# A new final stage with the token weights in PSUM and one comparison per tile, and separate buffers for two of the first unit's C products

**Profiler page.** One profiled execution on the slowest core, in us unless ns is written; L12 is line 12 of the kernel. 1 busy time (PEld: TensorE's weight loads), 2 busy tenths in 40 slices (PEclk: granted clock), 3 DMA queues, 4 the chain that ended last, 5 costly groups with the idle time before them and its releaser, 6 DMA issues.

```text
span 277.1 us, 3258 instructions; the slowest of 8 cores (266.7 to 277.1 us)
## 1 busy us (share of the span) xinstructions
PE 237.5 (86%) x967; PEld 84.4 (30%) x967; DVE 197.7 (71%) x277; ACT 147.7 (53%) x243; POOL 168.1 (61%) x118
## 2 busy tenths in 40 slices
PE   6789998976999488999899989999999998497890
PEld 2344223321222222333233323332333323143350
DVE  2445677685158853898999989997989987028473
ACT  1445342437752459949944893469333553345550
POOL 1200299690129997849796989786995999402001
PEclk9599999979999979999999999999999999559595
DMA  5998131200110100120112021202001200000002
GB/s 146 247 208 303 59 115 69 76 0 1 46 70 1 68 8 2 38 76 25 52 40 75 4 76 38 69 7 78 38 7 69 78 0 0 1 1 0 2 0 57
DMA packets 9128, 15.59 MB, mean 56 GB/s; under 512 B 2100, under 2 KB 2228, under 8 KB 9112
## 3 DMA queue, kind: packets, MB, share of 16 engines
q1 hardware_dynamic: 8816, 14.55, 16.7%
q10 hardware_dynamic: 296, 0.84, 1.1%
HBM read 13.42 MB, written 1.97 MB: 56 GB/s over the span
## 4 chain that ended last, share of the span: by engine, by line
PE 47%; ACT 20%; POOL 16%; issue 7%; DVE 5%; DMA 3%; ACTq 0%; SPq 0%; DVEq 0%; POOLq 0%
PE psum L698 45%; POOL y_part L391 10%; ACT psum L561 6%; DMA front<-in_first 3%; ACT L538 2%; ACT L534 2%; ACT L526 1%; ACT L543 1%; DVE states L1163 1%; ACT xc L511 1%; POOL states L400 1%; ACT x_rms L473 1%; POOL power L372 1%; DVE states L1147 1%; POOL front L400 1%
## 5 line engine op out<-in xcount | busy, mean ns | idle before, releaser
L561 ACT ACTIVATE psum<-psum,a_neg 128x512 f32<-128x512 f32 x96 | 59.8, 659 | 53.6 <-PE psum L698 53.4
L391 POOL TENSOR_TENSOR y_part<-states,c_all 128x1024 f32<-128x1024 f32 x22 | 51.4, 2352 | 32.8 <-ACT c_all L553 23.3
L698 PE MATMUL psum<-delta,pick 32*128 32x512 f32 x192 | 64.0, 647 | 0.0
L391 POOL TENSOR_TENSOR y_part<-gamma,c_all 128x1024 f32<-128x1024 f32 x24 | 56.1, 2354 | 1.9 <-DVE gamma L1163 1.9
L1163 DVE TENSOR_TENSOR_SCAN states<-psum,states 128x512 f32<-128x512 f32 x36 | 43.5, 1247 | 4.3 <-ACT psum L561 3.9
L698 PE MATMUL psum<-du,pick 32*128 32x512 f32 x136 | 42.7, 644 | 1.6 <-DVE states L1147 1.2
L1147 DVE TENSOR_TENSOR states<-psum,b_all 128x1024 f32<-128x1024 f32 x28 | 33.8, 1206 | 12.8 <-PE psum L698 8.1
L698 PE MATMUL psum<-y_part,fw_weights 128*32 128x512 f32 x184 | 31.5, 630 | 3.1 <-POOL y_part L391 3.1
L1163 DVE TENSOR_TENSOR_SCAN gamma<-psum,gamma,states 128x512 f32<-128x512 f32 x24 | 29.2, 1266 | 1.6 <-ACT psum L561 1.6
L698 PE MATMUL psum<-zeros 128*128 128x512 f32 x52 | 28.7, 635 | 0.8 <-DVE states L1163 0.6
L698 PEld LDWEIGHTS psum<-delta,pick 32*128 32x128 f32 x192 | 18.1, 185 | 34.6 <-issue 34.5
(11 more groups left out here) (138 smaller groups left out, 308.3 us busy)
## 6 DMA issues: line engine op xcount, KB each, us to landing
gamma<-in_gamma_t SPq DMA_DIRECT2D x8, 512.0 KB, 17.5
states<-u_rows SPq DMA_DIRECT2D x16, 256.0 KB
front<-u_rows SPq DMA_DIRECT2D x12, 256.0 KB
u_rows<-du SPq DMA_DIRECT2D x6, 256.0 KB, 2.0
front<-in_first SPq DMA_DIRECT2D x1, 504.0 KB, 7.8
fw_weights<-in_pack_fw ACTq DMA_DIRECT2D x1, 442.5 KB, 11.6
ffn_weights<-in_pack_ffn SPq DMA_DIRECT2D x1, 391.5 KB, 15.9
bw_weights<-in_pack_bw ACTq DMA_DIRECT2D x1, 362.0 KB, 6.5
```

Of the source, the lines that this page charges most:

```text
L391: g_.tensor_tensor(y_part(J), h[d][:, 2 * j:2 * j + 2, :], c_all[:, u % 2, :].rearrange("p (o t) -> p o t", o=1).to_broadcast([P, 2, CH]), ...
L561: a.activation(o[:, :], o[:, :], ACT.Exp, scale=a_neg[:, n:n + 1]).then_inc(decay_done, 1)
L698: return t_.matmul(o, lhsT, rhs, start=start, stop=stop, **kw)
```

**Timings so far.**

| what | value |
| --- | --- |
| time, median of 2 runs (lowest to highest) | 279.4 us (279.05 to 279.76) |
| the profiled execution's own time | 278.88 us |
| its span on the slowest core (core 3) | 277.1 us |
| busy share of the span: PE, VectorE, GpSimd, ScalarE | 86%, 71%, 61%, 53% |
| mean granted TensorE clock of that core | 0.927 |
| granted clock from 234.3 to 250.0 us, from 250.0 to 277.1 us | 0.58, 0.75 |
| PE busy from 180 to 210 us, from 210 to 234.3 us | 29.34 of 30, 23.34 of 24.3 us |
| VectorE busy from 234.3 to 250.0 us, from 250.0 to 277.1 us | 2.95, 16.44 us |
| chunk 0's normalized rows are turned by TensorE from | 255.42 us |
| last comparison ends, last VectorE instruction ends | 268.06, 273.48 us |
| share of the chain that ended last: PE, ScalarE, GpSimd, VectorE | 47%, 20%, 16%, 5% |

**Task.**

```python
def reference(x, txt, ...):
    # L0_tok: q, k, v = x @ W + b; scores = q k^T (1024 x 1024)
    # y = ((d_gamma * scores) @ v) @ Wo + bo;  prelu
    h = _L0_tok_ref(x, ...)
    h = jnp.concatenate([h, txt], axis=1)            # (8, 1536, 64)
    h = h + _L0_attn_ref(_layernorm(h), ...)         # x + two Mamba mixers, forward and flipped
    h = h + _L0_ffn_ref(_layernorm(h), ...)
    return h

def mamba_mixer(x, ...):                             # d_inner 128, d_state 16
    ...
    dA = jnp.exp(jnp.einsum('bld,dn->lbdn', delta, A))
    dBu = jnp.einsum('bld,bln,bld->lbdn', delta, Bm, xc)
    def step(h, inp):
        a, b = inp
        h = a * h + b
        return (h, h)
    _, hs = jax.lax.scan(step, h0, (dA, dBu))
    y = jnp.einsum('lbdn,bln->bld', hs, Cm) + xc * Dp
    y = y * jax.nn.silu(z)
    return y @ out_proj.T

def _L0_ffn_ref(x, attention_mask, wr, br, w1, b1, w2, b2):
    weights = (jnp.einsum('bsd,do->bso', x, wr) + br)[..., 0]
    k = max(1, int(CAPACITY * s))
    kk = k - 1 if k > 1 else 1
    _, idx = jax.lax.top_k(weights, k)
    sel_idx = idx[:, :kk]
    sel = jnp.take_along_axis(x, sel_idx[:, :, None], axis=1)
    h = jax.nn.gelu(jnp.einsum('bkd,dh->bkh', sel, w1) + b1)
    y = jnp.einsum('bkh,hd->bkd', h, w2) + b2
    y = y * jnp.take_along_axis(weights, sel_idx, axis=1)[..., None]
    processed = jnp.zeros_like(x).at[batch_idx, sel_idx].set(y)
    return processed + x
```

**Modification.** The final stage now takes the router weights of a tile by a one-column product, keeps them in `stat3`, and turns them (broadcast) into rows that stay in the three PSUM banks 0 to 2. One comparison per tile covers the tile and all that follow it, with a mask `later` from memory. The FFN output is accumulated token by token in PSUM, bias included, and not copied or turned any more. The last C product is VectorE's, from a C that TensorE puts into PSUM again. Chunk 2's residual, norm, turn and weights move into the last unit; the last two chunks' work is put in another order. In the first unit the C products of pairs 6 and 7 get buffers of their own in the space of `gamma`, and in pair 7's step TensorE does the spreads of pairs 8 and 9 ahead of sums. The core of the diff, shortened:

```diff
             if J in (4, 5):
                 return (xc, sz)[J - 4][:, 0, CH:3 * CH].rearrange("p (i t) -> p i t", i=2)
+            if J in (6, 7):
+                return h[0][:, 2 * J - 8:2 * J - 6, :]
             return y_ring[:, J % 4, :, :]
...
-        hid, y_t = carve(gamma[:, :, :, :].rearrange("p h s t -> p (h s t)"), 2 * L, L // 2)
-        w_row = x_pair[:, 0:L]
+        starts = [sum((NT - k) * P for k in range(j)) for j in range(NT + 1)]
+        hid, won = carve(gamma[:, :, :, :].rearrange("p h s t -> p (h s t)"), 2 * L, starts[NT] // 2)
         hid = hid.rearrange("p (g t) -> p g t", g=2)
-        higher = states[:, 0:NT * L // 2].bitcast(BF16).rearrange("p (j t) -> p j t", j=NT)
+        won = won.bitcast(BF16)
+        higher = [won[:, starts[j]:starts[j + 1]] for j in range(NT)]
+        later = x_pair[:, 0:L]
+        w_row = psum[:, 0:NC, :].rearrange("p c t -> p (c t)")
...
-        COMPARE_ORDER = [*range(TC, NT), *range(TC)]
+        COMPARE_ORDER = [11, 10, 9, 8, 4, 5, 6, 7, 0, 1, 2, 3]
...
-        LAST_OUT = bank[5]
+        Y_OUT = [Y_BANK[:, 0:TC * DM], Y_BANK[:, TC * DM:2 * TC * DM], SIDE[:, 0:TC * DM]]
...
-            for lo, up, ready, value in ((TC, NT, final, 7), (0, TC, out_ready, 1)):
+            sp.wait_ge(conv_mm, NU)
+            sp.wait_ge(z_mm, NU)
+            sp.dma_start(later[:, :], T["later"]).then_inc(later_in, 16)
...
                 J, (d, _) = pair(u, j), UNITS[u]
                 pool.wait_ge(scanned, 2 * J + 2)
                 pool.wait_ge(c_copied, u + 1)
-                if J not in (4, 5):
-                    at_least(pool, state_added, 2 * (J - 3))
+                if J in (6, 7):
+                    pool.wait_ge(sc_mixed, J - 3)
+                elif J in range(8, 12):
+                    pool.wait_ge(state_added, 2 * (J - 7))
+                elif J > 11:
+                    pool.wait_ge(state_added, 2 * (J - 3))
                 g_.tensor_tensor(y_part(J), h[d][:, 2 * j:2 * j + 2, :],
                                  c_all[:, u % 2, :].rearrange("p (o t) -> p o t", o=1).to_broadcast([P, 2, CH]),
...
-                    c_product(u, j)
+                    if pair(u, j) < NU * PAIRS - 1:
+                        c_product(u, j)
...
+                    if u == NU - 1 and j == 3:
+                        coefficients3(1)
...
-            coefficients3(1)
...
-                act.wait_ge(ones_row, 1)
-                for odd in range(2):
-                    a.activation(xl_t[0:DM, cols(c)].rearrange("p (t o q) -> p t o q", o=2, q=P)[:, :, odd, :],
-                                 SIDE[DM * odd:DM * (odd + 1), 0:2 * P].rearrange("p (t q) -> p t q", q=P),
-                                 ACT.Copy).then_inc(xt_copied, 1)
-            def weight_row(m):
-                act.wait_ge(row_mm, m + 1)
-                a.activation(w_row[:, cols(FINAL_ORDER[m])], SIDE[:, :], ACT.Copy).then_inc(row_copied, 1)
+                a.activation(xl_t[0:DM, cols(c)], SIDE[0:DM, :], ACT.Copy).then_inc(xt_copied, 1)
+            def weights(m):
+                act.wait_ge(ffn_in, 16)
+                act.wait_ge(columns_mm, m + 1)
+                a.activation(stat3[:, WT, tiles(FINAL_ORDER[m])], SIDE[:, 0:TC], ACT.Identity, bias=W["b_r"]).then_inc(weighed, 1)
+            def hidden(m):
+                act.wait_ge(part_done, PAIRS * (NU - 1))
+                for hg in range(2):
+                    act.wait_ge(hid_mm, 2 * m + hg + 1)
+                    a.activation(hid[:, hg, cols(FINAL_ORDER[m])], bank[4 + hg][:, :], ACT.Gelu_apprx_tanh,
+                                 bias=W["b_1"][:, hg:hg + 1]).then_inc(hid_done, 1)
...
                         if j == 1:
                             final_rows(0, xl, 0, xl_done)
                         if j == 2:
+                            final_rows(0, x_sum, 1, x_summed)
+                        if j == 3:
                             turned(0)
                         if j == 4:
-                            weight_row(0)
-                            final_rows(0, x_sum, 1, x_summed)
-            def hidden(m):
-                for hg in range(2):
-                    act.wait_ge(hid_mm, 2 * m + hg + 1)
-                    a.activation(hid[:, hg, cols(FINAL_ORDER[m])], bank[HID_BANKS[m] + hg][:, :], ACT.Gelu_apprx_tanh,
-                                 bias=W["b_1"][:, hg:hg + 1]).then_inc(hid_done, 1)
-            def ffn_out(m):
-                c = FINAL_ORDER[m]
-                act.wait_ge(ffn_mm, m + 1)
-                for odd in range(2):
-                    rows = slice(DM * odd, DM * (odd + 1))
-                    last = a.activation(y_t[rows, c * 256:(c + 1) * 256].rearrange("p (t q) -> p t q", q=P),
-                                        bank[HID_BANKS[m]][rows, :].rearrange("p (t o q) -> p t o q", o=2, q=P)[:, :, odd, :],
-                                        ACT.Identity, bias=W["b_2"][rows, 0:1])
-                last.then_inc(y_t_done, 1)
-            final_rows(1, xl, 0, xl_done)
+                            weights(0)
+                            final_rows(1, xl, 0, xl_done)
             turned(1)
-            weight_row(1)
+            weights(1)
+            nc.scalar.preload_act_table_set("gelu_apprx_tanh_and_others")
             hidden(0)
+            hidden(1)
             final_rows(1, x_sum, 1, x_summed)
             final_rows(2, xl, 0, xl_done)
             turned(2)
-            weight_row(2)
-            ffn_out(0)
-            hidden(1)
+            weights(2)
             hidden(2)
             final_rows(2, x_sum, 1, x_summed)
-            ffn_out(1)
-            ffn_out(2)
...
+            def c_rows_again():
+                d, c = UNITS[NU - 1]
+                pe.wait_ge(scanned, 2 * END - 3)
+                mm(bank[0][:, :], bc_w[:, d, 1, :], xc[:, d, cols(c)]).then_inc(c_again, 1)
...
-                    if u == NU - 2:
-                        pe.wait_ge(row_copied, 1)
-                    o = SIDE
                 else:
-                    pe.wait_ge(drive_done, by_vector(NU * PAIRS))
-                    o = LAST_OUT
+                    pe.wait_ge(weighed, 2)
                 for i in range(TC):
-                    last = mm(o[:, i * DM:(i + 1) * DM], y_gate[:, i * P:(i + 1) * P], W["out_w"][:, d * DM:(d + 1) * DM])
+                    last = mm(SIDE[:, i * DM:(i + 1) * DM], y_gate[:, i * P:(i + 1) * P], W["out_w"][:, d * DM:(d + 1) * DM])
                 last.then_inc(out_mm, 1)
...
-                pe.wait_ge(part_done, J + 1)
+                if J < NU * PAIRS - 1:
+                    pe.wait_ge(part_done, J + 1)
+                else:
+                    pe.wait_ge(last_part, 1)
...
             def turn3(m):
                 c = FINAL_ORDER[m]
                 pe.wait_ge(xl_done, m + 1)
-                pe.wait_ge(added, NU - 2 + m if m < 2 else NU - 1)
-                at_least(pe, wcol_done, m)
-                for q in range(2):
-                    t = TC * c + 2 * q
-                    last = t_.transpose(SIDE[:, q * P:(q + 1) * P], xl[:, t:t + 2, :].rearrange("p t d -> p (t d)"), ident)
+                pe.wait_ge(added, NU if m == 2 else NU - 1)
+                at_least(pe, weighed, m)
+                for q in range(TC):
+                    last = t_.transpose(SIDE[0:DM, q * P:(q + 1) * P], xl[:, TC * c + q, :], ident)
                 last.then_inc(turned3, 1)
-            def router(m):
+            def weight_columns(m):
+                c = FINAL_ORDER[m]
                 pe.wait_ge(ffn_in, 16)
-                pe.wait_ge(ones_row, 1)
-                pe.wait_ge(xt_copied, 2 * m + 2)
-                mm(SIDE[:, :], W["w_r"], xl_t[:, cols(FINAL_ORDER[m])]).then_inc(row_mm, 1)
-            def weight_columns(m):
-                pe.wait_ge(row_copied, m + 1)
-                if m == 0:
-                    pe.wait_ge(added, NU - 1)
+                pe.wait_ge(xt_copied, m + 1)
                 for q in range(TC):
-                    t = TC * FINAL_ORDER[m] + q
-                    last = t_.transpose(SIDE[:, q:q + P], w_row[:, t * P:(t + 1) * P], ident)
-                last.then_inc(wcol_mm, 1)
+                    t = TC * c + q
+                    last = mm(SIDE[:, q:q + 1], xl_t[0:DM, t * P:(t + 1) * P], W["w_r"][0:DM, :])
+                last.then_inc(columns_mm, 1)
+            def weight_rows(m):
+                c = FINAL_ORDER[m]
+                pe.wait_ge(weighed, m + 1)
+                pe.wait_ge(scanned, 2 * NU * PAIRS - 2 + (c == 2))
+                if c == 0:
+                    pe.wait_ge(last_part, 1)
+                for t in range(TC * c, TC * (c + 1)):
+                    last = t_.transpose(w_row[:, t * P:(t + 1) * P], stat3[:, WT, t:t + 1].to_broadcast([P, P]), ident)
+                last.then_inc(row_turned, 1)
+            def hidden(m):
+                pe.wait_ge(ffn_in, 16)
+                pe.wait_ge(xt_copied, m + 1)
+                pe.wait_ge(drive_done, by_vector(END))
+                for hg in range(2):
```

(193 more changed lines are left out.)

21 lines of the change are left out of this document (8 added, 13 removed).

**Forecast.** The prediction took two places to set the end: GpSimd's 9.39 us wait in the first unit and the 42.9 us final stage. Savings of 4 and about 11 us took 279.4 to about 264.5 us, range 259.5 to 269.5.

**After the run.** Change in run time: -0.92%.

| | median | lowest to highest | runs |
| --- | --- | --- | --- |
| kernel before | 278.86 us | 274.25 to 298.38 | 20 |
| changed kernel | 274.72 us | 271.49 to 279.35 | 21 |

The ratio of the changed kernel to the one before is 0.9908, with a 95% interval of 0.9868 to 0.9947: faster by about 0.9%, or 2.6 us. The forecast was 264.5 us with a range of 259.5 to 269.5. The ratio is taken from undisturbed runs alone, so it differs a little from that of the two medians.

A forecast was written before the change was run, and what follows sets the result against it.

The forecast's parts named there:

- Own buffers let the seventh and eighth C products run inside a wait of GpSimd, and the start of the third unit moves by 4 us: First unit: products 6 and 7 run inside GpSimd's 9.39 us wait; 4 us taken, though coefficients could come about 7 earlier.
- the sum: Whole kernel: 6.5 + 2 + 1 + 2.5 - 0.7, about 11 us, plus 4 from the first unit.
- The last unit takes 0.7 us more: Last unit: it gains about 0.7 us of VectorE work, subtracted from the forecast saving.
- The gate comes 1.5 us earlier: Final stage: VectorE's last product ends about 1 us before GpSimd's did, so the gate comes about 1.5 us earlier.
- The residual's addition comes 10 us earlier: Final stage: the projection follows almost at once, so add_out, at 250.6 before, comes about 10 us earlier.
- Chunk 0's turn comes 6.5 us earlier: Final stage, TensorE: two chunks' FFN products, 2.5 to 4 us each, precede the turn, leaving it about 6.5 us earlier.
- From the turn to the first comparison 2 us are saved: Final stage: this stretch, 5 us before, shortens by about 2 us since the weights stay in PSUM.
- The comparisons of chunk 0 take 1 us less: Final stage: chunk 0's four comparisons, 5376 columns at about 1.1 ns each, still come last and take about 1 us less.
- The steps behind them take 2.5 us less: End of final stage, behind the comparisons: 5.4 us becomes 3 without turned outputs and with fewer steps, 2.5 less.
- The case against that I named: Last unit: chunk 2's work stalls spreads, TensorE's clock falls, first unit's gain is lost: 281 us; over 2% slower 0.01.
- The final stage before, 42.9 us to the end of the span: Final stage of the kernel before: the prediction's baseline, 42.9 us after the last scan.

**Why the prediction missed.**

The forecast was 264.5 us and the measured median 274.72 us. The main cause: after the change TensorE's queue is the limit of the final stage, and its clock is at the lower level for most of it (0.62 in the mean of the cores, 0.82 before). With eight products of zeros of 512 columns added to that queue, about 8.5 us of extra work, the changed kernel took 268.37 us, ratio 0.9703 (0.9631 to 0.9774) to the kernel before, where the change itself reached 0.9908. The clock over the final stage was 0.97 instead of 0.62, and the stage fell from 36.6 us in the mean of the cores (33.0 to 38.5) to 31.1 us on each.

- *Own buffers let the seventh and eighth C products run inside a wait of GpSimd, and the start of the third unit moves by 4 us: right.* The wait of 9.39 us went. With this part alone the third unit's first scan came 3.6 us earlier in the mean of the cores (118.3 to 114.7 us), and so did the last scan. Taken out of the full change, it moved the third unit's first scan by 3.6 us as well (112.3 to 115.9 us). In time it is worth less than the 4 us of the sum: with the new final stage alone the kernel took 276.83 us beside 276.65 (ratio 1.0002), so the 0.9% measured, about 2.6 us, belongs to the first unit.
- *The last unit takes 0.7 us more: mis-sized.* From its first scan's start to its last one's it took 27.1 us in the mean of the cores, 25.3 before, so 1.8 us more; its shortest core (26.6 us) was above the longest one before (25.5). The third unit's first scan had come 6.0 us earlier with the whole change (112.3 us), and the last scan was 4.4 us earlier.
- *The gate comes 1.5 us earlier, since VectorE's last product ends sooner: wrong.* On the slowest core the gate started 7.0 us after the last scan, 4.5 us before. The product waited 2.1 us for TensorE to make C again, a step that takes 1.1 us at the upper level and 2.1 at the lower. Two chunks' weight rows also stand ahead of the last sums. On the two cores still at the upper level the gate started 3.9 us after the last scan, where it had been 3.6 to 4.1 on six cores before: no gain there either, so this step is wrong apart from the clock.
- *The residual's addition comes 10 us earlier: 6.5 us.* It came 9.9 us after the last scan, 16.4 us before. The projection does follow almost at once. The missing 3.5 us are the gate's, which came 4.0 us later than forecast. With the fills the addition came 6.7 us after the last scan on every core, 9.7 us earlier than before.
- *Chunk 0's turn comes 6.5 us earlier: this is the step that failed.* It came 20.6 us after the last scan instead of 21.2, 0.6 us earlier. Of the 5.9 us that are missing, 3.5 are the late addition. The other 2.4 lie behind it: the forecast left 8.3 us from the addition to the turn, and 10.7 passed. I had named the FFN products in front of the turn but priced them at 2.5 to 4 us each. Mostly at the lower level one took 3.2 to 3.7 us and its bias 0.7 to 1.2 us more, and other work in the queue took up to twice its time. The rows were ready 5.5 us before the turn. With the clock held up by the fills the turn came 16.9 us after the last scan although three fills of 1.1 us stood in the queue ahead of it; without their time that is an estimated 7.6 us earlier than before. Order is not the cure: with the two groups moved behind chunk 0's rows the turn came 5.4 us earlier than in the changed kernel, and the kernel took 278.8 us, ratio 1.0012, because TensorE then had the same work left at the lower clock.
- *From the turn to the first comparison 2 us are saved: wrong.* 5.3 us, as before (5.05). The one-column products took 1.83 us; in the run with fills they took 1.05.
- *The comparisons of chunk 0 take 1 us less: right.* 6.2 us instead of 7.6.
- *The steps behind them take 2.5 us less: wrong.* They took 6.1 us, 5.4 before. VectorE waited 3.66 us for ranks that stood behind the last FFN group. With the clock held up they took 3.9 us.

On the slowest cores the steps behind the last scan add up to about 1 us (39.3 to 38.2 us for the stage) where the sum has 12. The cores were not alike: on the two that kept the upper level until about 12 us after the last scan the turn came about 4 us earlier than on six cores before (15.3 and 15.8 us after the last scan instead of 19.7 to 19.9), and the stage took 33.0 and 33.4 us instead of 35.2 to 35.4.

The sum has no term for the clock. The case against that I named, a fall to the lower clock through chunk 2's work in the last unit, came in part: on six of the eight cores the level was the lower one from about 1 us or less before the last scan's end (on the slowest core from 230.1 to 236.9 us, after a wait of 1.35 us for ScalarE that stands on the other cores too), but the first unit's gain was not lost. The second fall was in no part of the prediction. On the slowest core TensorE had no gap from 229.5 us to past 251.5 us, the level fell at about 243.7 us, and the clock was 0.50 from there to the end of the stage; from 243.8 to 251.5 us PE was busy 7.70 of 7.70 us. The kernel before was busy for less of its stage (28.37 of 39.28 us on its slowest core, against 34.68 of 38.23), much of that time with products of 512 columns, and its clock came back to between 0.96 and 1.00 in parts of it. The Trainium skill, "TensorE: Matmul & The Clock Gate", section "What's actually happening", says that the throttled level is the default and that activity releases it. The fills fit that. The same page's section "Why this matters for your kernels" advises against idle gaps between bursts of matmuls, to avoid drops. Here the level fell, and stayed low, in a stretch with no gap in the records at all, and for this case the measurement decides: the idle gaps don't account for it.

That the narrow products are part of it was shown by making each FFN output with two products of 512 columns instead of eight of 64. The final stage fell from 36.6 to 31.5 us in the mean, at a clock of 0.80 instead of 0.62. A group costs the same at equal level (1.93 and 2.00 us), so this is the clock's gain. That kernel's time, ratio 0.9832 (0.9709 to 0.9955), is too uncertain to say more. How much of the drop belongs to the narrow FFN products and how much to one-column products and turns of 128 columns was not separated, nor which of the eight fills are needed.

One more error lies in the baseline. The final stage before, 42.9 us to the end of the span, was read on the slowest core, where a spell at the lower clock had made it 39.3 us up to VectorE's last instruction. Six of the eight cores took 35.2 to 35.4 us there. Some of the forecast gain was measured from a spell that the new stage has too.

**What to carry to other kernels.**

Before a stage is filled with small products on TensorE, read the granted clock of the stretch beside its busy time, and price every row at the lower level too. If the queue then becomes the critical path, cutting copies and waits on the other engines gives nothing (here a ratio of 1.0002). Test the clock by adding wide products of zeros: if the stage gets shorter with more work, the clock was the limit. Read a stage on all cores, since the slowest may hold a spell that the others don't.

**What the runs showed of the hardware that was not expected.**

TensorE's records can be gapless at the lower clock: 7.70 of 7.70 us busy at 0.50 in the changed kernel, right behind 6.70 of 6.70 us busy at 1.00. In the changed kernel the level in the last unit also differed by core, and the gate's start after the last scan came at 3.9, 5.5 or 7.0 us accordingly. With the fills all eight cores had the same final stage, within 0.05 us of 31.13 us, at clocks of 0.95 to 1.00.
